# q, k, v and attention as one program; the context and its weights loaded in the first layer

### What is the reference?

```python
x = x + _L0_attn_ref(_layernorm(x), W_qkvb, W_o, ln_g, ln_b)       # fast weights, 16 heads of 64
x = x + _L0_xattn_ref(_layernorm(x), ctx_768, Wq, Wk, Wv, Wout, bout)
x = x + _L0_ffn_ref(_layernorm(x), router_w, w1, w2)
...
# cross-attention: 8 heads of 128, all 2048 tokens against all 2048 context rows
qh = _split_heads(jnp.einsum('bnq,qi->bni', x, Wq))
kh = _split_heads(jnp.einsum('bmc,ci->bmi', context, Wk))
vh = _split_heads(jnp.einsum('bmc,ci->bmi', context, Wv))
sim = jnp.einsum('hid,hjd->hij', qh, kh) * SCALE
mean = jnp.mean(sim, axis=-1, keepdims=True)
attn = jax.nn.softmax((sim - mean) * 1.5 + mean, axis=-1)
out = jnp.einsum('hij,hjd->hid', attn, vh)
...
return jnp.einsum('bni,iq->bnq', out, Wout) + bout
```

### What does the change do?

The two programs `ci_` and `xa_` become one, `cross_block`, in shared memory, with the scores' banks as those of the transposes and three banks for projections. The last 16 q units (heads 4 to 7) are formed in slots 0 to 4 of head 0, 4 + 3 + 3 + 3 + 3, each slot's after its scores; the first chunks are read back while earlier q units are formed, and head 0's chunks for head 1 move to slots 10 to 14. The first layer loads `w_k`, `w_v` and the context into memory that its own tensors have left, spreads its weights in a ring of 5 instead of 9, and takes the statistics of 14 of the 16 row tiles among its last outputs.

```diff
...
+STATED = TILES - 2
 SOLVES = ((0, 0), (1, 0), (0, 1), (1, 1))
-WRING, WFIRST = 9, 5
-
-
-def fast_weight_block(nc, x, w_qkvb, w_o, ident, hall, xe, dots_d, wts_d, beta_d):
+WRING = 5
+WST, CTX = 0, 4 * 4 * 1024
...
-        for name, span in (("wqk", 4 * 2 * DC * NH * 2 * DH), ("F", 4 * 2 * BLKS * (2 * BLK + 2)),
-                           ("hT", 4 * 2 * DC * TOK), ("dots", 4 * 2 * HALVES * T * 2 * HN * CELL), ("wtok", 4 * TILES * NH * T),
-                           ("ebuf", 4 * 2 * 2 * CHUNK), ("DR", 4 * HG * BLKS * HN * CELL), ("tmp", 4 * 2 * 7 * GCOL),
-                           ("wv", 4 * 2 * DC * NH * DH)):
+        for name, span in (("wv", 4 * 2 * DC * NH * DH), ("dots", 4 * 2 * HALVES * T * 2 * HN * CELL),
+                           ("wtok", 4 * TILES * NH * T), ("wqk", 4 * 2 * DC * NH * 2 * DH),
+                           ("F", 4 * 2 * BLKS * (2 * BLK + 2)), ("hT", 4 * 2 * DC * TOK), ("ebuf", 4 * 2 * 2 * CHUNK),
+                           ("DR", 4 * HG * BLKS * HN * CELL), ("tmp", 4 * 2 * 7 * GCOL)):
...
+                if n == 1:
+                    sp.wait_ge(v_mm, TILES)
+                    for at, src in ((0, w_k), (2, w_v)):
+                        sp.dma_start(wst[:, at], src[0:P, :]).then_inc(ahead, 16)
+                        for r in (0, C2):
+                            sp.dma_start(wst[r:r + C2, at + 1], src[P:CD, :]).then_inc(ahead, 16)
+            rows = context.rearrange("a b c -> (a b) c").rearrange("(m p) c -> p m c", p=P)
+            sp.dma_start(cnat[:, :, 0:CD], rows).then_inc(ahead, 16)
+            sp.dma_start(cnat[:, :, CD:2 * P], rows[:, :, P:CD]).then_inc(ahead, 16)
             sp.wait_ge(filled, 16 * (GATE // P + 1))
+            sp.wait_ge(ahead, 16 * 8)
...
-            if m < WFIRST:
+            if m < WRING:
                 eng.wait_ge(dr_out, 16 * HALVES * (1 + 2 * HG))
-            elif m < WRING:
-                eng.wait_ge(v_mm, TILES)
             else:
                 eng.wait_ge(pv_mm, m - WRING + 1)
...
+            def row_statistics(n):
+                dve.wait_ge(res_done, n + 1)
+                dve.bn_stats(st[:, n], hall[:, n]).then_inc(ln, 1)
+                dve.wait_ge(ln, TILES + 12 + 2 * n + 1)
+                dve.bn_aggr(stats[:, n], st[:, n]).then_inc(ln, 1)
...
-            spread_units(PVS // 2, PVS // 2 + 6)
+            spread_units(PVS // 2, PVS // 2 + WRING)
             for n in range(T):
                 residual(n)
-            spread_units(PVS // 2 + 6, PVS)
+            spread_units(PVS // 2 + WRING, PVS)
             for n in range(T, TILES):
                 residual(n)
+                if n % 2 and n < TILES - 1:
+                    for m in range(5 * (n - T) // 2 - 2, min(5 * (n - T) // 2 + 3, STATED)):
+                        row_statistics(m)
...
+        for name, span in (("kT0", 4 * 2 * TOK), ("moved", 4 * 3 * TOK), ("kT1", 4 * 2 * TOK), ("pT", 4 * 4 * TOK),
+                           ("tq", 4 * 8 * TOK), ("v", 4 * 2 * TOK), ("probs", 4 * TOK), ("qT", 4 * 2 * 2 * GCOLS)):
...
+        CRING, RING, MRING, PRING = 2, 2, 3, 4
+        HALF = TOK // 2
...
+        OUTS = 5
+        z = home("ci_z", "moved", [P, TILES, D])
+        wq = [home(f"ci_wq{a}", "kT1", [P, 2, XH * XD], F32R, a * 4 * TOK) for a in (HI, LO)]
+        zT = [home(f"ci_zT{a}", "pT", [P, DC, TOK], F32R, a * 4 * 2 * TOK) for a in (HI, LO)]
+        outs = home("ci_outs", "v", [P, OUTS, UNIT])
+        xres = home("ci_x", "probs", [P, TILES, D])
+        wkv = [home(f"ci_wkv{a}", "tq", [P, 4, XH * XD], F32R, a * 4 * 2 * TOK) for a in (HI, LO)]
+        cT = [home(f"ci_cT{a}", "tq", [P, TOK], F32R, (4 + a) * 4 * TOK) for a in (HI, LO)]
...
+        S = ctx.enter_context(nc.psum_tensor("xa_S", [P, 4, 512], F32))
+        O = ctx.enter_context(nc.psum_tensor("xa_O", [P, GCOLS], F32))
+        Y = [ctx.enter_context(nc.psum_tensor(f"xa_Y{i}", [P, 2, D], F32)) for i in range(2)]
+        mxp = ctx.enter_context(nc.psum_tensor("xa_mxp", [P, 512], F32))
+        tp = [S[:, i] for i in range(4)]
+        pj = [O[:]] + [y[:].rearrange("p a b -> p (a b)") for y in Y]
+        PJ = len(pj)
...
+        Q0 = KU + VU
+        AMONG = (4, 3, 3, 3, 3)
+        EARLY = UNITS - sum(AMONG)
...
+        def among(s):
+
+            if s >= len(AMONG):
+                return range(0)
+            return range(EARLY + sum(AMONG[:s]), EARLY + sum(AMONG[:s + 1]))
+
+        def written(eng, n):
+
+            eng.wait_ge(stored[n % OUTS], 16 * (n // OUTS + 1))
...
+            if h == 0:
+                return {1: [("q", 0, 1)], 4: [("q", 0, 2)], 5: [("v", 0, 0)], 6: [("v", 0, 1)], 7: [("v", 0, 2)],
+                        8: [("v", 0, 3)], 9: [("q", 0, 3)], 10: [("k", 1, 0)], 11: [("k", 1, 1)], 12: [("k", 1, 2)],
+                        13: [("q", 1, 0)], 14: [("k", 1, 3)]}.get(i, [])
...
-            rows = ctx_in.rearrange("a b c -> (a b) c").rearrange("(m p) c -> p m c", p=P)
-            sp.dma_start(cnat[:, :, 0:CD], rows).then_inc(c_in, 16)
-            sp.dma_start(cnat[:, :, CD:2 * P], rows[:, :, P:CD]).then_inc(c_in, 16)
-            for at, src, arrived in ((0, w_k, wk_in), (2, w_v, wv_in)):
-                sp.dma_start(wst[:, at], src[0:P, :]).then_inc(arrived, 16)
-                for r in (0, C2):
-                    sp.dma_start(wst[r:r + C2, at + 1], src[P:CD, :]).then_inc(arrived, 16)
...
+            for n in range(Q0 + 4):
+                store(n)
+            sp.wait_ge(tp_full, CTX_BANKS + Z_BANKS)
+            for n in range(FIRST):
+                for u in units_of(order[n]):
+                    written(sp, u)
+                sp.dma_start(staged(n), source(order[n])).then_inc(first_in[n], 16)
+            for n in range(Q0 + 4, UNITS):
+                store(n)
+            sp.dma_start(woh[:], w_out[0:XD, :]).then_inc(wo_in, 16)
...
-            row_stats(range(TILES))
-            variances(0, TILES)
+            row_stats(range(STATED, TILES))
+            variances(0, TILES - STATED, range(STATED, TILES), stats)
...
             def project(n, ops):
-                if n >= 4:
-                    pe.wait_ge(pj_out, n - 3)
+                if n >= PJ:
+                    pe.wait_ge(pj_out, n - PJ + 1)
                 for k, (a, b) in enumerate(ops):
-                    last = pe.matmul(pj[n % 4][:], a, b, start=(k == 0), stop=(k == len(ops) - 1))
+                    last = pe.matmul(pj[n % PJ], a, b, start=(k == 0), stop=(k == len(ops) - 1))
                 last.then_inc(pj_mm, 1)
...
+                project(n, [(weight(a, WQ + c)[:, cols], zT[b][:, c, blk]) for c in range(DC) for a, b in PARTS])
+
+            for n in range(Q0, EARLY):
+                project_q(n)
             def scores(s):
...
+                if p == 0:
+                    pe.wait_ge(pj_out, UNITS)
...
+                for n in among(s):
+                    project_q(n)
...
+            weight_high(WK, 0)
+            for n in range(CTX_BANKS):
+                high_part(n)
+            no_low(1, WKS)
+            weight_high(WV, 2)
+            no_low(3, WVS)
+            root(0)
+            for n in range(KU):
+                copy_out(n)
+            root(1)
+            for n in range(VU):
+                if n == 4:
+                    act.wait_ge(shift_ready, 1)
+                    for m in range(T, TILES):
+                        last = act.activation(z[:, m], hall[:, m], ACT.Identity, bias=shift[:, m - T:m - T + 1],
+                                              scale=rstd[:, 1, m:m + 1])
+                    last.then_inc(z_ready[1], 1)
+                    act.wait_ge(wq_in, 16)
+                    weight_high(WQ, 0)
+                if z_bank_before(n) is not None:
+                    high_part(z_bank_before(n))
+                copy_out(KU + n)
...
+                for u in units_of(order[n]):
+                    written(act, u)
...
+                if kind == "v" and h == 0 and part == 0:
+                    for u in range(UNITS - OUTS, UNITS):
+                        written(act, u)
...
+            for n in range(Q0, Q0 + 8):
+                copy_out(n)
             for n in range(FIRST, FIRST + CRING):
                 load(n)
-            for c in chunks_of(-1):
-                chunk_high(c)
+            act.wait_ge(w_lo, 6)
+            for n in range(Q0 + 8, EARLY):
+                copy_out(n)
+                if n - Q0 - 8 < FIRST:
+                    chunk_high(order[n - Q0 - 8])
...
+                for n in among(s)[:1]:
+                    copy_out(n)
...
+                for n in among(s)[1:]:
+                    copy_out(n)
...
```

More of the change, by code:

```diff
@@ L165, in fast_weight_block @@
         filled = sem("filled")
+        ahead = sem("ahead")
         UNITS = len(GRAM_UNITS)
@@ L711, with cross_block @@
 QU = XH * TOK // UNIT
[L714 removed]
+GT = 4
+GCOLS = GT * P
+SLOTS = XH * TILES
+LAG = 7
+AHEAD = 4
+QUADS = 4
+def cross_block(nc, x, ln_g, ln_b, bout, w_q, w_out, wst, cnat, ident, hall, stats, qd, kd, vd):
     with ExitStack() as ctx:
```

(163 more changed lines are left out.)

358 lines of the change are left out of this document (93 added, 265 removed).

### What did one profiled run look like?

The page is one execution under the profiler, slowest core; times in us unless marked ns, Lnnn a source line. Parts: engine busy times, 40 slices in busy tenths (PEclk is TensorE's granted clock), DMA queues, the critical chain, the costliest instruction groups (busy, mean ns, idle before and its releaser), DMA issues. The chain is left out here.

```text
span 1515.6 us, 21915 instructions
## 1 busy us (share of the span) xinstructions
PE 1351.2 (89%) x7240; PEld 1109.0 (73%) x7240; DVE 1130.3 (75%) x1726; ACT 937.7 (62%) x1278; POOL 866.2 (57%) x525
## 2 busy tenths in 40 slices
PE   3999999978996679999999999999999999856797
PEld 3778888866785457777777777777777777646797
DVE  6789999927410578888888888888888888956354
ACT  3444434205654367887877878878888778633584
POOL 1300002205401158998988988989989889503453
PEclk9999999998998689999999999999999999985799
DMA  9102020118655166777776777777777777636572
GB/s 271 10 6 64 1 72 20 29 46 277 215 193 192 34 175 185 201 210 186 209 200 190 208 192 198 214 187 206 202 196 209 187 185 201 160 81 241 180 245 92
DMA packets 196445, 241.40 MB, mean 159 GB/s; under 512 B 58499, under 2 KB 101893, under 8 KB 196336
## 3 DMA queue, kind: packets, MB, share of 16 engines
q1 hardware_dynamic: 132032, 143.13, 32.9%
q10 hardware_dynamic: 62256, 91.04, 22.1%
q0 software_dynamic: 2048, 5.90, 1.0%
HBM read 64.79 MB, written 41.32 MB: 70 GB/s over the span
## 5 line engine op out<-in xcount | busy, mean ns | idle before, releaser
L1165 POOL TENSOR_TENSOR xa_pT<-xa_moved,xa_pT 128x1024 fp32r<-128x1024 f32 x244 | 580.8, 2401 | 48.6 <-ACT xa_pT L1261 47.8
L1192 PE MATMUL xa_S<-xa_kT,xa_qT 128*128 128x512 f32 x1536 | 406.1, 415 | 65.2 <-ACT xa_probs L1267 48.4
L1192 PEld LDWEIGHTS xa_S<-xa_kT,xa_qT 128*128 128x128 f32 x1536 | 291.9, 195 | 161.0 <-ACT xa_probs L1267 78.9
L1207 PE MATMUL xa_O<-xa_pT,xa_v 128*128 128x512 f32 x1536 | 376.4, 395 | 9.2 <-ACT xa_oT L1286 5.0
L1267 ACT ACTIVATE xa_probs<-xa_S,xa_nb 128x1024 f32<-128x1024 f32 x256 | 286.2, 1118 | 96.8 <-DVE xa_nb L1323 72.5
L1207 PEld LDWEIGHTS xa_O<-xa_pT,xa_v 128*128 128x128 f32 x1536 | 291.9, 191 | 73.8 <-ACT xa_oT L1286 6.4
L1333 DVE STREAM_TRANSPOSE xa_tq<-xa_probs 128x1024 f32<-128x1024 f32 x256 | 316.9, 1238 | 32.5 <-ACT xa_probs L1267 30.4
L1261 ACT ACTIVATE xa_pT<-xa_moved 128x1024 fp32r<-128x1024 f32 x256 | 269.8, 1060 | 85.1 <-issue 67.0
L1318 DVE TENSOR_REDUCE xa_mx<-xa_S 128x1 f32<-128x1024 f32 x128 | 155.8, 1217 | 113.7 <-PE xa_S L1192 112.9
L1320 DVE TENSOR_REDUCE xa_mxp<-xa_S 128x1 f32<-128x1024 f32 x128 | 157.6, 1231 | 21.8 <-PE xa_S L1192 16.7
L448 PE MATMUL fw_pp<-fw_hT,fw_wqk 128*128 128x512 f32 x384 | 100.2, 411 | 9.9 <-DVE fw_F L594 8.3
(11 more groups left out here) (200 smaller groups left out, 1733.1 us busy)
## 6 DMA issues: line engine op xcount, KB each, us to landing
xa_moved<-xa_tq SPq DMA_DIRECT2D x1024, 64.0 KB, 2.1
xa_moved<-xa_tq ACTq DMA_DIRECT2D x1024, 64.0 KB, 2.1
heads_k<-ci_outs SPq DMA_DIRECT2D x32, 256.0 KB, 2.0
heads_v<-ci_outs SPq DMA_DIRECT2D x32, 256.0 KB, 2.2
heads_q<-ci_outs SPq DMA_DIRECT2D x32, 256.0 KB, 2.0
xa_chunk<-heads_v ACTq DMA_DIRECT2D x32, 256.0 KB, 3.3
ex_w1s<-in_L_ffn_w_dram SPq DMA_DIRECT2D x8, 1024.0 KB, 6.7
ex_w2s<-in_L_ffn_w_dram SPq DMA_DIRECT2D x8, 1024.0 KB, 9.2
```

The costliest lines, as they stand in the source:

```text
L1165: pool.tensor_tensor(quadrants(pT[LO], r), unit_moved(r), quadrants(pT[HI], r).bitcast(F32), ALU.subtract).then_inc(lo_ready, 1)
L1192: last = pe.matmul(S[:, k], qT[a][:, i // GT % 2, q], kT[b][:, h % 2, k * 512:(k + 1) * 512], start=(n == 0), stop=(n == 2))
L1207: last = pe.matmul(O[:], v[a][:, j * P:(j + 1) * P], pT[b][:, r % PRING, k], start=(j == 0 and n == 0), stop=(j == JT - 1 and n == 2))
```

### How fast was the old version?

| | |
|---|---|
| measured, median of 3 | 1516.37 us (1513.5 to 1517.41) |
| profiled execution | 1517.31 us, span 1515.6 us |
| PE, DVE, ACT, POOL busy | 1351.2, 1130.3, 937.7, 866.2 us |
| mean granted TensorE clock | 0.948 |

### Did it help?

New time over old: 0.9732, so faster.

| | before | after |
|---|---|---|
| measured, median | 1515.07 us | 1476.53 us |
| ratio, with 95% interval | | 0.9732 (0.9692 to 0.9771) |
| profiled execution, its span | 1517.31, 1515.6 us | 1479.12, 1477.3 us |
| PE, DVE, ACT, POOL busy | 1351.2, 1130.3, 937.7, 866.2 us | 1344.4, 1132.8, 935.0, 867.6 us |
| mean granted TensorE clock | 0.948 | 0.961 |

One disturbed execution counts in the median of after but not in the ratio, by which the kernel takes 1474.5 us beside 1515.07 us. Measured once more on another chip it took 1475.51 us beside 1518.78 us, ratio 0.9714 (0.9685 to 0.9742). So the gain is 41 to 43 us; 46 us were forecast. Busy times hardly moved: it is waiting that went.

What follows compares the result with a forecast made beforehand. Where the change acts, TensorE was taken to be the bound or to wait at two seams; 12 + 14.6 + 21.8 + 2 - 2.5 - 2 = 46 us gained gave 1470 us, range 1461 to 1484 us.

Steps and rivals of the forecast that it cites:

- First seam: Before k: context and k weights loaded ahead leave about 10 us of waiting, k starts from 343, 12 us gained.
- Second seam: Between the q units and the first scores: k and q loaded and split while q units run, 14.6 us gained.
- The 2 us to spare: In slots 0 to 4: 2 us gained beyond hiding all 21.8 us of the late q units.
- q units in slots 0 to 4: 16 late q units, 21.8 us of TensorE, all hidden in slots of about 7.2 us, which their exponentials also need.
- The ring: First layer: the shorter spread ring holds VectorE at the start of both halves, 2.5 us lost.
- Three banks and a fuller ScalarE: Three projection banks instead of four lose about 1 us around the rows' scaling, ScalarE's fuller queue 1 us more.
- The forecast slower case: New placement and shifted chunk plan lengthen all 128 slots by 0.43 us: 55 us more, 1525 us; chance of slower 0.025.

### Why was the forecast right in its direction and size, and where it missed?

The forecast was 1470 us, 46 us less than before, by a sum of two seams, hidden q units and some costs. Measured were 1474.5 us by the ratio 0.9732 (0.9692 to 0.9771), and 1475.51 us beside 1518.78 us on a second chip, so 41 to 43 us less. **The main cause of the gain is that TensorE no longer waits at the two places where one program handed over to the next, and that half of the q work runs inside waits of the first slots.** With the first loads put back into the second program the kernel was 13.7 us slower, with all q units formed before the first scores 20.0 us, and with the first chunks besides read back only after the last q store another 14.3 us, together 48.0 us. In the kernel before, the shorter spread ring alone costs 5.2 us (2.7 to 7.4). That leaves 42.8 us, and 43.3 us were measured on the chip of the first three. Part of this closeness is chance, as each of the four has an uncertainty of several us.

The first trace of the changed kernel gives the same account in time. The first layer ends 2.3 us later; the first seam gives 13.3 us; the way from the first k to the first q takes 3.5 us more; the q units and the second seam together give 36.6 us; the first scores at the full clock give 1.4 us, and slots 0 to 4 give 2.7 us. At slot 5 the kernel is 48.2 us ahead. Up to there the forecast of 46 us was nearly right term by term, with small misses on both sides. It put nothing behind slot 4, and from slot 16 on 6 to 8 us were lost in the two traces.

- **First seam, forecast 12 us.** With the loads put back into the second program TensorE waited 10.01 us for the context and 5.57 us for the k weights' low part, and the kernel was 13.7 us slower. Right. k was forecast to start at 343 and started at 344.03, with the first layer ending 2.3 us later; against that layer's end the seam shrank by 13.3 us.
- **Second seam, forecast 14.6 us.** With the chunks read back only after the last q store, in one program still, TensorE waited 13.08 us for the split of q and the kernel was 14.3 us slower. Right, and it was the uncovered round trip, not the change of program. The 2 us to spare of the next term belong here too: slots 0 to 4 took 38.0 us with this wait, behind which the first scores run at the lower clock, and 35.5 us without it, both with all q units early.
- **q units in slots 0 to 4, forecast 21.8 us hidden.** With all q units early the kernel was 20.0 us slower, and the five slots took 35.5 us instead of 35.4 us. The size is right. The reason is only partly the one given. The forecast took a slot's exponentials to need about the 7.2 us of a mixed slot. At full clock a slot without q needs 5.7 to 5.9 us; it becomes 7.3 to 8.4 us only because TensorE idles for 2.82 us of each slot and its granted clock falls from 0.99 to 0.71. The q units thus pay for some 6 of their 21.8 us by keeping the clock at its upper level, 2.4 GHz. The Trainium skill, "TensorE: Matmul & The Clock Gate", section "HAM oscillation — how this bites in real kernels", describes the same pattern: waits between short bursts of matmuls put the array back to half clock again and again, and a loop order without these waits keeps it warm. The traces here agree: score blocks of 4.48 to 5.49 us without q, 2.88 us with q. The waits in the page's example are for DMA and longer than the matmuls between them; here waits for ScalarE of 2.82 us, no longer than a score block, were enough.
- **The ring, forecast a loss of 2.5 us.** Right in kind and too small: the kernel before with only the ring shortened needed 3.8 us more in its trace and was 5.2 us slower. Of the 3.8 us, 2.1 us came in the first half and 1.7 us in the second. There VectorE has nine spreads instead of eight to do behind the first outputs, 1.39 us more on the path that ends the layer, which the forecast left out.
- **Three banks and a fuller ScalarE, forecast 2 us.** The step from the first k to the first q grew by 3.5 us in the first trace and by 2.2 us in the second. The wait for a bank grew from 2.37 to 3.50 us, as expected. Where the clock held behind it, as in three of the six traces with three banks, the step grew by only 0.7 to 1.0 us; in the first trace of the changed kernel the clock fell to 0.59 for 7 us. The size of this term is thus a matter of the execution.
- **A step that was missing.** Nothing in the sum allowed for SyncE's order. It stores the last three q units before it issues the first slot's moves; these began 7.0 us later than their data allowed, ScalarE waited 2.76 us for them and the next scores 4.37 us. With the moves issued before the three stores, slots 5 and 6 took 14.5 us instead of 16.1 us. The Trainium skill, "DMA: Bandwidth & Descriptors", section "Anatomy of one DMA — SWDGE (gpsimd) path", says that a wait on a semaphore is held by the sequencer that issues the DMA, ahead of dispatch; the trace agrees, with SyncE as that sequencer, as the moves, whose data were ready, stood behind stores that waited for copies.

What stays open is where the changed kernel loses 6 to 8 us between slot 16 and slot 127. In three traces with the three stores first, slots 16 to 126 took 707.6, 708.8 and 710.2 us; in the one with the moves first 702.7 us; in two of kernels whose slots are as before, 701.8 and 702.8 us; and in two with no q among the slots, whose moves were not held back either, 703.7 and 704.6 us. This fits the order of the DMA issues as a cause, but does not show it. From slot 0 to slot 16 the kernel with the moves first took 109.1 us and the changed kernel 109.0 and 109.7 us, so nothing of the 1.6 us won was left at slot 16. The timed gain of the new order, ratio 0.9698 (0.9669 to 0.9727) against 0.9714 (0.9685 to 0.9742), is inside the intervals. And the difference goes along with something that all these kernels have: single DMA issues of ScalarE that take 1 to 2 us longer than usual. In head 1, which took 106.3 and 104.6 us in the two traces of the changed kernel and 100.1 us with the moves first, these ran over by 4.5, 4.4 and 0.8 us. Over 48 such stretches of sixteen slots in eight traces each us of it goes with some 1.1 us more, correlation 0.85. What makes these issues long, and whether the order of the moves has a part in it, was not tried.

The forecast slower case, all slots lengthened by 0.43 us, did not come: the mean of slots 16 to 126 went from 6.32 us to 6.37 and 6.40 us.

### What carries over to other kernels?

A boundary between two stages costs what its first loads, splits and round trips take with nothing beside them; load the next stage's first operands while the last one still computes, and read intermediate results back while later ones are being formed. In a loop bound by latency, independent matmuls can be worth more than the idle time that they fill, as they also keep the clock up; look at the idle share of such a loop at both clock levels before calling it full. And when work is laid into another stage, look at the order of every queue that it passes, the DMA-issuing one too: three stores ahead of the first moves held these back by 7.0 us and lengthened two later slots by 1.6 us. Do not take what a single trace loses far behind the change for its effect before other kernels' traces have shown how much such a stretch varies.

### What did the runs show of the hardware?

- After a wait of TensorE of 2.37 us the granted clock held at 1.00 in both traces with four banks. After one of 3.50 us at the same place of the program it averaged 0.59 over 7 us in one trace and 0.76 in two, and held at 1.00 in three.
- A loop in which TensorE worked 2.9 us and idled 2.8 us kept its clock for two rounds (0.99) and then ran at a mean of 0.71.
- Single DMA issues on ScalarE that took up to 3.21 us for two where two usually take 1.2 us, some 30 us apart, in the kernel before and after alike; with one of them the next exponentials and scores came late:

```profile
567.51 3.21 ACTq L939 DMA_DIRECT2D xa_moved<-xa_tq  x2
...
573.65 1.65 PE L1254 MATMUL xa_S<-xa_kT,xa_qT 128*128 128x512 f32 x3 [2.26 <-ACT xa_probs L1382]
```

Some 1.1 us more for sixteen slots go with each us of such excess, as said above; what makes these issues long was not tried.
